# First tile's share P/(P+eps) from a hyperbolic tangent, beta sums on VectorE, projection weights loaded ahead of W1

### Which function is being tuned?

```python
x = X; xn = layernorm(x)
# recurrent branch on xn
Z = layernorm(xn) * gamma + beta
A = sigmoid(Z @ Wa.T + ba);  P = cumprod(A, axis=1)
S = cumsum((Z @ Wb.T + bb) / (P + 1e-8), axis=1)
attn = (Z @ Wc.T + bc) * (P * (h0 + S)) + xn
# ternary feed-forward branch on xn
ffn = gelu(xn @ ternary(W1).T + b1) @ ternary(W2).T + b2
out = x + attn + ffn
# ternary(w) = clip(round(w / mean|w|), -1, 1)
```

### What does the change do?

For the first tile alone, sigmoid(y) is replaced by (1 + tanh(y/2))/2: ScalarE makes tanh(y/2) behind the first and the second gelu (`balance`), and VectorE makes x·tanh + x in two passes; the factor 2 goes into the starting state and is taken out in `mixed`. The beta sums become row products with accumulation on VectorE. Wb and Wc are loaded right behind Wa, and W1 after them without a wait. The first tile's gates are projected and evaluated by halves, the high parts of both gates ahead of the low; all weights are turned ahead of the gate projections; the sums of |W2| move behind the gates; the W1 transposes get a semaphore each; the first tile's second input projection moves from the fifth up-projection to the sixth.

```diff
 # loads
-            sp.wait_ge(piece_loaded[PIECES - 2], 16)
-            sp.dma_start(w1_rows..., W1...).then_inc(w1_loaded, 16)
             for i, w in ((1, Wb), (2, Wc)):
                 sp.dma_start(w_proj[:, i * KB:(i + 1) * KB, :], ...
+            sp.dma_start(w1_rows..., W1...).then_inc(w1_loaded, 16)
...
 # ScalarE
+            def balance(e):
+                act.wait_ge(log_done, e + 1)
+                nc.scalar.activation(keep[:, e, :], keep[:, e, :], ACT.Tanh, scale=0.5).then_inc(keep_done, 1)
...
-            log(0, 0)
+            for k in range(KB):
+                half = slice(k * FF, (k + 1) * FF)
+                magnitude_sums(1 + k, w2_rows[:, half], magnitudes[:, half], w2_loaded[k])
             high_first(1, x_turned, x_turn_slot[1], x_hi, x_hi_first)
-            log(0, 1)
-            keeps(0)
+            for e in range(KB):
+                log(0, e)
...
-                    if f >= 1:
+                    if t == 0 and f < KB:
+                        balance(f)
+                    elif t == 0 and f < G_BUFFERS:
+                        g_high(t, f - KB)
+                        if f == G_BUFFERS - 1:
+                            g_high(t, f - 1)
+                    elif f >= 1:
                         g_high(t, f - 1)
-                    if t + 1 < TILES and f == (3 if t == 0 else 1):
+                    if t + 1 < TILES and f == (4 if t == 0 else 1):
                         high_z(t + 1)
...
 # TensorE
-            for h in range(2):
-                pe.wait_ge(zn_done, HSUBS * (h + 1))
-                turn_half(h, zn, slot[2 + h], z_turned)
-                if h == 0:
-                    sum_beta(slot[1][:, HALF + KB:HALF + 2 * KB], 0, KB)
+            turn_half(0, zn, slot[2], z_turned)
+            pe.wait_ge(gamma_ready, 1)
+            turn_weights(turned_rest, 1, 3)
+            pe.wait_ge(zn_done, SUBS)
+            turn_half(1, zn, slot[3], z_turned)
...
-                    if f == (4 if t == 0 else 5):
+                    if f == 5:
                         project_in(t, 1)
...
 # VectorE
+            def sum_beta(j0, j1):
+                for j in range(j0, j1):
+                    if j % KB == 0:
+                        dve.wait_ge(proj_loaded[j // KB], 16)
+                    nc.vector.scalar_tensor_tensor(w_beta[:, j, :], w_proj[:, j, :], 1.0, beta_rows[:], ALU.mult, ALU.mult,
+                                                   accum_out=beta_sums[:, j:j + 1]).then_inc(beta_summed, 1)
...
+                if t == 0:
+                    nc.vector.scalar_tensor_tensor(keep[:, e, :], in_slot[:], bias, keep[:, e, :],
+                                                   ALU.add, ALU.mult).then_inc(share_done, 1)
+                    dve.wait_ge(share_done, e + 1)
+                    nc.vector.scalar_tensor_tensor(in_slot[:], in_slot[:], bias, keep[:, e, :],
+                                                   ALU.add, ALU.add).then_inc(term_done, 1)
+                else:
+                    nc.vector.scalar_tensor_tensor(in_slot[:], in_slot[:], bias, keep[:, e, :],
+                                                   ALU.add, ALU.mult).then_inc(term_done, 1)
```

More of the change, by code:

```diff
@@ L41, in build @@
     assert L == 1024 and KB == 2 and FB == 8 and D == 2 * P and FF == L and TILES >= 3
-    PROJ_BIAS, STATE0, B2, BETA, B1 = 0, NPROJ, NPROJ + KB, NPROJ + 2 * KB, NPROJ + 3 * KB
+    PROJ_BIAS, STATE0, B2, B1 = 0, NPROJ, NPROJ + KB, NPROJ + 2 * KB
     NPAR = B1 + FB
@@ L103, in build @@
         gamma_scaled = sb("gamma_scaled", [P, KB])
-        ones = sb("ones", [P, 1])
+        state_doubled = sb("state_doubled", [P, KB])
+        beta_rows = sb("beta_rows", [P, D])
+        beta_sums = sb("beta_sums", [P, NPROJ])
         abs_sums = sb("abs_sums", [P, 1 + KB])
@@ L125, in build @@
         w2_tern = flat(g_lo, 6, 8)
-        w_beta = flat(state, 0, 2)[:, 0:NPROJ * D].rearrange("p (k n) -> p k n", k=KB)
+        w_beta = flat(state, 0, 2)[:, 0:NPROJ * D].rearrange("p (j d) -> p j d", d=D)
         piece_loaded = [sem(f"piece_loaded{i}") for i in range(PIECES)]
@@ L148, in build @@
         par_scaled_made = sem("par_scaled_made")
-        beta_weighted = sem("beta_weighted")
+        beta_loaded = sem("beta_loaded")
+        state_doubled_made = sem("state_doubled_made")
         beta_summed = sem("beta_summed")
@@ L157, in build @@
         w1_ternary = sem("w1_ternary")
-        w1_turned = sem("w1_turned")
+        w1_turned = [sem(f"w1_turned{h}") for h in range(2)]
         w2_rounded = sem("w2_rounded")
@@ L186, in build @@
         x_lo_turned = sem("x_lo_turned")
+        first_gate_summed = sem("first_gate_summed")
+        first_gate_done = sem("first_gate_done")
         gate_summed = sem("gate_summed")
@@ L194, in build @@
         read_summed = sem("read_summed")
+        share_done = sem("share_done")
         term_done = sem("term_done")
@@ L218, in block_sums, with first_gate, zero_column @@
             return slot[2][:, 0:D] if last_block(t, s) else pair_sums(s // 2)[:, s % 2 * D:(s % 2 + 1) * D]
-        def gate_slot(t, e):
-            return slot[e] if t == 0 else slot[2 + e]
+        def first_gate(h, e):
+            return slot[e][:, 0:HALF] if h == 0 else slot[2][:, e * HALF:(e + 1) * HALF]
+        def zero_column(t):
+            return slot[0 if t == 0 else 2][:, 0:1]
         in_slot, read_slot = slot[2], slot[3]
         x_turn_slot = (slot[3], slot[1])
+        turned_first = [slot[0][:, k * D:(k + 1) * D] for k in range(KB)]
+        turned_rest = [slot[k][:, HALF:L] for k in range(KB)]
         def pair_sums(i):
@@ L237, in _ @@
             sp.dma_start(w_proj[:, 0:KB, :], Wa.rearrange("(k p) d -> p k d", p=P)).then_inc(proj_loaded[0], 16)
-            sp.wait_ge(piece_loaded[PIECES - 2], 16)
-            sp.dma_start(w1_rows.rearrange("p (f d) -> p f d", d=D),
-                         W1.rearrange("(f p) d -> p f d", p=P)).then_inc(w1_loaded, 16)
             for i, w in ((1, Wb), (2, Wc)):
@@ L243, in _ @@
                              w.rearrange("(k p) d -> p k d", p=P)).then_inc(proj_loaded[i], 16)
+            sp.dma_start(w1_rows.rearrange("p (f d) -> p f d", d=D),
+                         W1.rearrange("(f p) d -> p f d", p=P)).then_inc(w1_loaded, 16)
             for k in range(KB):
@@ L273, in store @@
                              tile_rows(t, s0, n).rearrange("p (s d) -> p s d", d=D)).then_inc(out_stored, 16)
-            sp.wait_ge(proj_loaded[2], 16)
+            sp.wait_ge(w1_loaded, 16)
             load_x(1)
@@ L279, in _ @@
                 sp.dma_start_transpose(w1T[:, h * FB // 2:(h + 1) * FB // 2].rearrange("p f k q -> p (f k) q"),
-                                       w1_tern[:, h * L:(h + 1) * L]).then_inc(w1_turned, 16)
+                                       w1_tern[:, h * L:(h + 1) * L]).then_inc(w1_turned[h], 16)
             load_x(2)
@@ L311, in _ @@
             nc.gpsimd.memset(log_floor[:], LOG_FLOOR).then_inc(pool_consts, 1)
-            nc.gpsimd.memset(ones[:], 1.0).then_inc(pool_consts, 1)
             def norm_rsqrts(t, c, done):
@@ L370, in low_gelu @@
                     pool.wait_ge(down_summed, PAIRS * t)
+                if t == 0 and f < 2:
+                    pool.wait_ge(w1_turned[f], 16)
                 if t == 0 and f == 6:
@@ L399, in _ @@
             for at, v in ((PROJ_BIAS, ba), (PROJ_BIAS + KB, bb), (PROJ_BIAS + 2 * KB, bc),
-                          (STATE0, h0.rearrange("a d -> (a d)")), (B2, b2), (BETA, beta), (B1, b1)):
+                          (STATE0, h0.rearrange("a d -> (a d)")), (B2, b2), (B1, b1)):
                 n = v.shape[0] // P
                 act.dma_start(par_rows[at:at + n, :], v.rearrange("(k p) -> k p", p=P)).then_inc(par_loaded, 16)
+            act.dma_start(beta_rows[:], beta.rearrange("(a d) -> a d", a=1).broadcast_to([P, D])
+                          ).then_inc(beta_loaded, 16)
             act.wait_ge(pool_consts, 3)
@@ L408, in high_weights @@
                 act.wait_ge(proj_turned, n)
-                width = (j1 - j0) * P
                 for k in range(KB):
-                    if n == 2 and k == KB - 1:
-                        act.wait_ge(beta_weighted, KB + 1)
-                    nc.scalar.activation(w_hi[:, k, j0 * P:j1 * P], src[:, k * width:(k + 1) * width], ACT.Copy,
+                    nc.scalar.activation(w_hi[:, k, j0 * P:j1 * P], src[k], ACT.Copy,
                                          scale=gamma_scaled[:, k:k + 1]).then_inc(proj_hi, 1)
@@ L428, in _ @@
             act.wait_ge(gamma_ready, 1)
-            high_weights(slot[0], 0, KB, 1)
+            high_weights(turned_first, 0, KB, 1)
             high_first(0, z_turned, slot[2], z_hi[0], z_hi_first)
@@ L432, in _, with first_gates @@
             high_first(1, z_turned, slot[3], z_hi[0], z_hi_first)
[L433 to L436, removed]
+            high_weights(turned_rest, KB, NPROJ, 2)
+            def first_gates():
+                act.wait_ge(bias_ready, 1)
```

(168 more changed lines are left out.)

### What did one profiled run look like?

One profiled execution on the slowest core, in us unless ns is written; L12 is line 12 of the kernel. 1 busy time (PEld: TensorE's weight loads), 2 busy tenths in 40 slices (PEclk: granted clock), 3 DMA queues, 4 the chain that ended last, 5 costly groups with the idle time before them and its releaser, 6 DMA issues.

```text
span 203.9 us, 3151 instructions
## 1 busy us (share of the span) xinstructions
PE 196.8 (97%) x1232; PEld 123.4 (61%) x1232; DVE 134.4 (66%) x184; ACT 139.8 (69%) x133; POOL 137.3 (67%) x131
## 2 busy tenths in 40 slices
PE   5699999999999999999999999999999999999994
PEld 4485664445858844444689744444689744446994
DVE  3886999999999587779996446867172225281023
ACT  2149999996967979956947579948978057729100
POOL 1647998999999899793989815674980035655600
PEclk9999999999999999999999999999999999999999
DMA  6996279550555414051631315053801300000014
GB/s 178 275 334 196 51 188 211 171 101 2 113 99 103 154 51 93 13 103 26 117 66 51 103 56 103 0 103 59 150 0 51 130 28 0 0 0 3 0 60 146
DMA packets 39961, 18.81 MB, mean 92 GB/s; under 512 B 29686, under 2 KB 39692, under 8 KB 39948
## 3 DMA queue, kind: packets, MB, share of 16 engines
q1 hardware_dynamic: 39904, 18.62, 36.7%
q10 hardware_dynamic: 44, 0.01, 0.0%
HBM read 7.09 MB, written 4.19 MB: 55 GB/s over the span
## 4 chain that ended last, share of the span: by engine, by line
PE 73%; POOL 8%; ACT 6%; DVE 6%; DMA 2%; issue 2%; SPq 1%; ACTq 0%; POOLq 0%
PE slot L663 25%; PE slot L563 23%; PE slot L649 19%; POOL g_lo L373 4%; PE slot L656 3%; ACT g_hi L478 2%; DMA gelu<-in_L_attn_Wa_dram 2%; DVE keep L838 2%; POOL zn L330 2%; ACT g_lo L426 2%; PE slot L584 2%; POOL rsqrts L317 1%; DVE bn L734 1%; ACT gelu L498 1%; SPq L235 1%
## 5 line engine op out<-in xcount | busy, mean ns | idle before, releaser
L373 POOL TENSOR_TENSOR g_lo<-gelu,g_hi 128x1024 f16<-128x1024 f32 x32 | 73.3, 2314 | 40.9 <-ACT g_hi L478 40.8
L498 ACT ACTIVATE gelu<-slot,par 128x1024 f32<-128x1024 f32 x32 | 35.6, 1113 | 29.6 <-PE slot L649 29.5
L649 PE MATMUL slot<-x_hi,w1T 128*128 128x512 f16 x128 | 38.1, 379 | 0.0
L649 PE MATMUL slot<-x_lo,w1T 128*128 128x512 f16 x128 | 38.1, 379 | 0.0
L663 PE MATMUL slot<-w2T,g_lo 128*128 128x256 f16 x256 | 33.2, 273 | 0.0
L478 ACT CAST g_hi<-gelu 128x1024 f16<-128x1024 f32 x32 | 32.8, 1040 | 0.0
L663 PE MATMUL slot<-w2T,g_hi 128*128 128x256 f16 x256 | 28.9, 273 | 0.5 <-ACT g_hi L478 0.5
L877 DVE TENSOR_TENSOR rows<-slot,rows 128x512 f32<-128x512 f32 x15 | 10.3, 690 | 28.5 <-PE slot L656 27.0
L663 PEld LDWEIGHTS slot<-w2T,g_hi 128*128 128x128 f16 x256 | 24.9, 98 | 4.7 <-ACT g_hi L478 1.1
L663 PEld LDWEIGHTS slot<-w2T,g_lo 128*128 128x128 f16 x256 | 25.0, 98 | 2.8
L563 PE MATMUL slot<-z_hi,w_hi 128*128 128x512 f16 x88 | 22.6, 379 | 0.1
(11 more groups left out here) (91 smaller groups left out, 255.9 us busy)
## 6 DMA issues: line engine op xcount, KB each, us to landing
out_dram<-rows SPq DMA_DIRECT2D x15, 256.0 KB, 2.1
rows<-in_L_attn_X_dram SPq DMA_DIRECT2D x3, 1024.0 KB, 6.4
rows<-in_L_attn_X_dram SPq DMA_DIRECT2D x4, 256.0 KB, 3.5
g_hi<-in_L_ffn_W_dram SPq DMA_DIRECT2D x1, 1024.0 KB, 6.5
gate<-in_L_ffn_W_dram SPq DMA_DIRECT2D x2, 512.0 KB, 7.9
gelu<-in_L_attn_Wa_dram SPq DMA_DIRECT2D x1, 256.0 KB, 4.8
gelu<-in_L_attn_Wb_dram SPq DMA_DIRECT2D x1, 256.0 KB, 6.8
gelu<-in_L_attn_Wc_dram SPq DMA_DIRECT2D x1, 256.0 KB, 6.9
```

Source lines behind the costliest of these rows:

```text
L373: nc.gpsimd.tensor_tensor(g_lo[:, f, :], gelu[:, f % G_BUFFERS, :], g_hi[:, f, :], ALU.subtract).then_inc(g_lo_done, 1)
L498: nc.scalar.activation(gelu[:, f % G_BUFFERS, :], slot[f % 2][:], ACT.Gelu, bias=par[:, B1 + f:B1 + f + 1], scale=1.0 / ROW_SCALE).then_in ...
L649: mm = nc.tensor.matmul(dst[:, c], w1T[:, f, k, :], xs[:, half_subs(half), k, :], start=(k == 0 and n == 0), stop=(k == KB - 1 and n == 1))
```

### How fast was the old version?

| what | us |
|---|---|
| median of three runs | 205.59 |
| the profiled execution | 205.98 |
| its span | 203.9 |
| TensorE matmul busy | 196.8 (97%) |
| VectorE busy | 134.4 (66%) |
| ScalarE busy | 139.8 (69%) |
| GpSimd busy | 137.3 (67%) |

### What happened to the run time?

The kernel now needs 4.6% more time.

The changed kernel took 214.37 us (median of 4 runs, 213.86 to 215.61) beside 205.07 us for the kernel before (4 runs); the ratio is 1.0462, with a 95% interval of 1.0392 to 1.0532. The profiled execution has a span of 212.1 us against 203.9.

A forecast was written before the change was run, and what follows sets the result against it. VectorE's second state scan was to bound TensorE's restart: extra passes of 1.3 us each and +4.6 to the normalization's end put it near 60.5, +3.8 less a few tenths, giving 209.0 us (205.0 to 212.0).

The forecast's parts named there:

- the extra passes and their amplification: VectorE, first tile's two terms: +1.3 us each; next tile's normalization, slowed by GpSimd's residues, ends near 51.5 instead of 46.85, +4.6.
- the first term "near 33": VectorE's early work moves about but little is freed: the first tile's first term begins near 33 instead of 32.65 us.
- TensorE "about 2.5 us earlier": With beta sums off TensorE (1.84 us, plus 0.95 in the prologue), it reaches the next tile's gate projections about 2.5 us earlier.
- forecast of +3.8: At the next tile's gate projections, TensorE waits for VectorE's state scan, ending near 60.5: 60.5 − 56.74 = +3.8 us.
- a few tenths: After TensorE's late restart at the gate projections, a few tenths of the +3.8 us are caught up later.

### Why the direction was right and the size was not

**The main cause.** The kernel became slower because in it VectorE, no longer TensorE, sets when the second tile's gate projections begin. VectorE's second state scan, for which they wait, ended at 63.44 us instead of 54.56, later by 8.88; before, it had been 2.2 us ahead of TensorE. TensorE stood idle for 6.08 us. The largest part comes from the second pass in the first tile's two terms: with one pass in each (the pass that adds x + bias left out), the kernel took 207.34 us instead of 214.37; with one pass and the wait between the early loads put back it took 205.64, against 205.61 for the kernel before.

**Right: the extra passes and their amplification.** The prediction counted 1.3 us for each of the two extra passes; they measured 1.33 and 1.32. It said that a pass of the next tile's normalization on VectorE waits for a whole residue (low half of a gelu output) on GpSimd, so that a late start costs more than its lateness, and gave the eight passes 12.3 us; they took 12.23 against 9.29 before, five slow ones instead of three. By its own count (two or three passes of 0.64 us, five or six of 2.17) the sum would be 12.8 to 14.3 us; three and five came, the first of them only 0.41 us long. With the residues held back until the normalization was done they took 3.15. The Trainium skill says in "SBUF — State Buffer", section "Who interferes with whom", that VectorE and GpSimd share one pair of SBUF ports, and "it's an exclusive lock", held for a whole instruction that uses them by whichever of the two issues first. The trace agrees: a slow pass and a residue have nearly the same length, medians of 2216 and 2178 ns.

The good match of 12.3 and 12.23 owes something to luck. The prediction let the residues begin at 40.24 as before and took their start as independent of VectorE; they began at 43.52, later by the same 3.28 as VectorE's first term, because GpSimd's work ahead of them waits for VectorE's variances. VectorE's late start and theirs cancelled, so that only the extra pass shortened the normalization's lead over the residues, from 2.69 to 1.36 us (1.04 in the forecast).

**Missed, and the largest error: the first term "near 33".** The prediction let VectorE's first term begin 0.35 us later than the 32.65 of before: it took VectorE's early work as about equally long in the new order, and the loads as no later. (It also read that work as without a gap from about 17 us; VectorE waited 0.40 us at 19.65.) The first term began at 35.93, 2.9 us later than forecast. Part of it is the projection weights: without the wait between the loads, Wb, Wc, W1 and W2 were all issued while Wa was on its way, and Wa, issued at the same 2.8 us, let TensorE begin turning it at 9.58 instead of 7.59. With the wait alone put back it was 7.79, the first term began at 34.22, and the kernel took 213.1 us. With the wait and one pass in each term the first term began at 33.42. So 0.8 to 1.6 us of the lateness stay with the wait back; they lie in what else the change does ahead of the first term, and their cause stays open. One place that shows in the changed kernel's profile is the second weight scale, for which VectorE waited 0.85 us ahead of the second decay scan. Nor does the first term follow Wa alone: with the early loads TensorE began to turn Wa at 9.35, 9.58 and 10.58 us in three profiles, and the first term began at 34.60, 35.93 and 35.81. This term of the sum is known to about a microsecond.

**Missed as well: TensorE "about 2.5 us earlier".** It came to the gate projections at 63.58 − 6.08 = 57.50, later than the 56.74 of before. The 2.8 us of beta sums were really gone from it, but other delays used them up: with the wait between the loads alone put back it came at 61.88 − 6.08 = 55.80, so 1.7 us were the late weights. With the wait back and one pass it came at 55.01, and then waited for VectorE: the saving was worth nothing that these times show.

**Missed: the clock.** The sum counted nothing for the restart after the idle stretch, as if TensorE came back at full speed. The granted clock from 63.5 to 66.7 us was 0.56 of full, about the lower of TensorE's two levels (1.2 and 2.4 GHz), and the six groups of gate matmuls took 6.53 us instead of 5.18: +1.35.

The sum with measured terms: the restart moved by 63.58 − 56.74 = 6.84, and 1.35 for the clock gives 8.19, the difference of the spans (212.1 − 203.9) within 0.01. The forecast of +3.8 lacked 2.9 for the start of the first term and 1.35 for the clock, and it allowed a few tenths to be caught up later, of which nothing showed.

### What carries over to other kernels?

Work taken off the busiest engine pays only as far as the next engine's chain at the next meeting point allows; here VectorE was 2.2 us ahead of TensorE at one wait, and of the 8.88 us by which it became later the other 6.7 went into the time. When two engines delay each other by whole instructions, look at the longest duration in a group and not at the mean, and count how many instructions fall on the bad side of the other engine's start: 1.3 us of lateness against GpSimd cost 2.9 us more. Ask too whether the other engine's start depends on the first engine's work: lateness that both share costs only itself. Issuing later loads early can hold up the one load that everything waits for.

### What was not expected of the hardware?

A load can be made late by loads issued after it: Wa was issued at 2.79 us in the kernel before and at 2.78 in the changed one, but took 6.8 us to land instead of 4.8, with 2.5 MB of other weights issued behind it without a wait; with the wait put back it took 5.0, and 4.9 with one pass in each term besides.

An idle stretch of 6.08 us cost TensorE more than itself. These are the granted clocks (PEclk) of the stretches around the restart, in the view by windows of the kernel after (us, each engine's busy time, PEclk, DMA share, GB/s):

```profile
58.00:63.50 5.50, 0.00 (x0) 0.00 (x0) 5.39 (x5) 0.00 (x0) 5.40 (x5) 0.64 0.77 144
63.50:66.70 3.20, 3.12 (x9) 1.18 (x10) 3.20 (x8) 1.89 (x2) 3.20 (x7) 0.56 0.43 80
66.70:70.10 3.40, 3.40 (x17) 1.53 (x16) 3.36 (x6) 1.65 (x2) 0.64 (x2) 1.00 0.00 0
```

How many matmuls pay was not the same in two profiles: eight were slow in the changed kernel, twelve after an equally long wait with the wait between the loads put back (2.34 us lost instead of 1.35). After waits of 1.24 and 1.26 us, in the kernels with one pass in each term, none was.
